# First expert layer with the weight blocks stationary, so that its output comes out transposed

### Which function is being tuned?

```python
gate_logits = jnp.einsum('bsd,ed->bse', x, gate_w)
top_v, top_i = jax.lax.top_k(gate_logits, TOP_K)          # TOP_K = 2
gates = jax.nn.softmax(top_v, axis=-1)
...
for e in range(NUM_EXPERTS):                              # 8
    h = jax.nn.relu(jnp.einsum('bsd,fd->bsf', x, w1[e]))  # 256 -> 1024
    y = jnp.einsum('bsf,df->bsd', h, w2[e])               # 1024 -> 256
    out = out + combine[..., e, None] * y
```

### What was edited?

The operands of the first layer are exchanged. A block of 128 columns of the expert's weights is stationary, and the 128 tokens of the tile move; PSUM then holds the layer's output transposed, features on partitions, as the second layer wants it. A tile has 16 triples of 128-column products (eight blocks of features, two chunks of D) in place of four triples of 512-column ones. The eight fp32 transposes, `hidden_sb` and its ReLU pass are gone: ScalarE applies the ReLU as it rounds the high part out of PSUM, and VectorE subtracts it from max(PSUM, 0) in one operation. `hT_sb` and its PSUM banks are now double, by the parity of the tile. `expert(j, 0)` returns, as before, views of `w_sb` whose offset is a register.

```diff
@@ -234,8 +234,8 @@
             return x_sb[:, a:a + 2 * n].rearrange("p (u n) d -> p u (n d)", u=2).bitcast(dt)
-        hT_sb, xg_sb, gT_sb, y_sb = lent(0, 2), lent(8, 1), lent(10, 1), lent(12, 1, F32)
-        hidden_sb = x_sb[:, 4:8, :].rearrange("p a b -> p (a b)")
+        hT_sb = [lent(0, 2), lent(4, 2)]
+        xg_sb, gT_sb, y_sb = lent(8, 1), lent(10, 1), lent(12, 1, F32)
         row_sb = sb("row_sb", [P, 2, 1], U32)
         grow_sb = sb("grow_sb", [P, 2, 1], U32)
         zero_sb = sb("zero_sb", [P, D])
@@ -245,7 +245,7 @@
         xT_ps, q_ps, qT_ps, att_ps = bank[6], (bank[7], bank[2]), bank[0], bank[1]
         aT_ps, o_ps, x2T_ps, lg_ps = bank[4], (bank[5], bank[1]), bank[2], bank[3]
         within_ps, total_ps, slots_ps = bank[6], bank[7], bank[0]
-        h_ps, hT_ps, gT_ps, y_ps = bank[0:2], bank[2:4], bank[4][:, :].bitcast(F16), bank[5:7]
+        hT_ps, gT_ps, y_ps = (bank[0:2], bank[2:4]), bank[4][:, :].bitcast(F16), bank[5:7]
         total_sq = {(0, E): bank[3], (E, 2 * E - 2): bank[6], (2 * E - 2, 2 * E): bank[3]}
@@ -595,10 +594,9 @@
                 e = pe.value_load(exp_i[0:1, col(j)], min_val=0, max_val=E - 1)
                 return split(layer * E + e)
-            def products(dst, parts, first, last):
-                (s_hi, s_lo), (m_hi, m_lo) = parts
+            def products(dst, stationary, moving, first, last):
+                (s_hi, s_lo), (m_hi, m_lo) = stationary, moving
                 nc.tensor.matmul(dst, s_hi, m_hi, start=first, stop=False)
                 nc.tensor.matmul(dst, s_hi, m_lo, start=False, stop=False)
                 return nc.tensor.matmul(dst, s_lo, m_hi, start=False, stop=last)
@@ -608,21 +606,20 @@
                 w = expert(j, 0)
                 wait(pe, gT_done, j + 1)
                 for half in range(2):
-                    wait(pe, relu_done, (j - 1) * 2 + half + 1)
-                    for c in range(DC):
-                        last = products(h_ps[half][:, :],
-                                        ([gT_sb[:, par, (i * DC + c) * P:(i * DC + c + 1) * P] for i in range(2)],
-                                         [part[:, c * F + half * 512:c * F + (half + 1) * 512] for part in w]),
-                                        c == 0, c == DC - 1)
+                    if live(j - 2, ST):
+                        wait(pe, hlo_done, (j - 2) * 2 + half + 1)
+                    for q in range(FC // 2):
+                        f = (half * (FC // 2) + q) * P
+                        for c in range(DC):
+                            last = products(hT_ps[par][half][:, q * P:(q + 1) * P],
+                                            [part[:, c * F + f:c * F + f + P] for part in w],
+                                            [gT_sb[:, par, (i * DC + c) * P:(i * DC + c + 1) * P] for i in range(2)],
+                                            c == 0, c == DC - 1)
                     last.then_inc(hps_done, 1)
             def step4(j, par):
-                for half in range(2):
-                    wait(pe, relu_done, j * 2 + half + 1)
-                    if live(j - 1, ST):
-                        wait(pe, hlo_done, (j - 1) * 2 + half + 1)
-                    transpose(hT_ps[half], hidden_sb[:, half * 512:(half + 1) * 512], 4, hTps_done)
                 if live(j + 1, ST):
                     layer1(j + 1, 1 - par)
                 if live(j + 2, ST):
@@ -632,9 +629,8 @@
                 for c in range(FC):
                     if c % 4 == 0:
                         wait(pe, hlo_done, j * 2 + c // 4 + 1)
-                    last = products(y_ps[par][:, 0:D],
-                                    ([hT_sb[:, part, c * P:(c + 1) * P] for part in range(2)],
-                                     [part[:, c * D:(c + 1) * D] for part in w]), c == 0, c == FC - 1)
+                    last = products(y_ps[par][:, 0:D], [hT_sb[par][:, part, c * P:(c + 1) * P] for part in range(2)],
+                                    [part[:, c * D:(c + 1) * D] for part in w], c == 0, c == FC - 1)
                 last.then_inc(yps_done, 1)
             rows_T(0, 0)
             rows_T(1, 1)
@@ -800,17 +796,13 @@
             act.wait_ge(gate_done, 1)
             def step4(j, par):
+                if live(j - 1, ST):
+                    wait(act, yps_done, j - 1)
                 for half in range(2):
                     wait(act, hps_done, j * 2 + half + 1)
-                    if live(j - 1, ST):
-                        wait(act, hTps_done, (j - 1) * 2 + half + 1)
-                    nc.scalar.activation(hidden_sb[:, half * 512:(half + 1) * 512], h_ps[half][:, :], ACT.Relu).then_inc(relu_done, 1)
-                for half in range(2):
-                    wait(act, hTps_done, j * 2 + half + 1)
-                    if live(j - 1, ST):
-                        wait(act, yps_done, j)
-                    nc.scalar.copy(hT_sb[:, 0, half * 512:(half + 1) * 512], hT_ps[half][:, :]).then_inc(hhi_done, 1)
+                    nc.scalar.activation(hT_sb[par][:, 0, half * 512:(half + 1) * 512], hT_ps[par][half][:, :],
+                                         ACT.Relu).then_inc(hhi_done, 1)
                 if live(j - 1, ST):
                     gated(j - 1, 1 - par)
@@ -1258,7 +1250,8 @@
                 for half in range(2):
                     a, b = half * 512, (half + 1) * 512
                     wait(dve, hhi_done, j * 2 + half + 1)
-                    nc.vector.tensor_tensor(hT_sb[:, 1, a:b], hT_ps[half][:, :], hT_sb[:, 0, a:b], ALU.subtract).then_inc(hlo_done, 1)
+                    nc.vector.scalar_tensor_tensor(hT_sb[par][:, 1, a:b], hT_ps[par][half][:, :], 0.0, hT_sb[par][:, 0, a:b],
+                                                   ALU.max, ALU.subtract).then_inc(hlo_done, 1)
                 if live(j + 2, ST):
                     rows_out(j + 2, par)
             rows_out(0, 0)
```

More of the change, by code:

```diff
@@ L302, in build @@
             sem(n) for n in ("grow_done", "row_done", "gTps_done", "gT_done", "hps_done"))
-        relu_done, hTps_done = sem("relu_done"), sem("hTps_done")
         hhi_done, hlo_done, yps_done, y_done, added, grow_first = (
```

### What did one profiled run look like?

How to read it: one execution, slowest core, us unless ns; L and a number is a source line. 1 busy time by engine, 2 the same in 40 slices (tenths; PEclk the granted TensorE clock), 3 DMA queues, 4 the chain that set the end, 5 groups by cost and what they waited for, 6 DMA issues and landing times. The chain is left out here.

```text
span 541.0 us, 10124 instructions
## 1 busy us (share of the span) xinstructions
PE 416.0 (77%) x2442; PEld 290.5 (54%) x2443; DVE 268.5 (50%) x779; ACT 256.7 (47%) x499; POOL 229.3 (42%) x281
## 2 busy tenths in 40 slices
PE   6787356766638699631159999999999999999990
PEld 2343244554425365431127777777777777777770
DVE  2698768788726588869922322222232222223220
ACT  1576635566665765566113444333444433444430
POOL 0444627656224344422432445444444544444431
PEclk9799755777658655555559999999999999999996
DMA  6788910011272111610011222222222223222211
GB/s 194 228 272 271 357 72 1 1 39 39 51 263 105 59 59 58 227 37 0 0 39 22 39 39 40 40 47 39 48 39 39 39 40 47 39 48 39 39 21 19
DMA packets 22579, 41.83 MB, mean 77 GB/s; under 512 B 3393, under 2 KB 17090, under 8 KB 21410
## 3 DMA queue, kind: packets, MB, share of 16 engines
q1 hardware_dynamic: 12770, 23.01, 12.7%
q0 software_dynamic: 7488, 10.23, 11.6%
q10 hardware_dynamic: 2304, 8.39, 4.9%
HBM read 29.95 MB, written 9.57 MB: 73 GB/s over the span
## 5 line engine op out<-in xcount | busy, mean ns | idle before, releaser
L602 PE MATMUL bank<-w_sb,x_sb 128*128 x468 | 145.2, 310 | 1.8 <-ACT x_sb L821 1.2
L603 PE MATMUL bank<-w_sb,x_sb 128*128 x468 | 145.2, 310 | 0.0
L604 PE MATMUL bank<-w_sb,x_sb 128*128 x468 | 145.2, 310 | 0.0
L1261 DVE TENSOR_TENSOR x_sb<-bank,x_sb 128x512 f16<-128x512 f32 x78 | 50.3, 686 | 131.5 <-ACT x_sb L813 131.4
L920 POOL DMA_INDIRECT out<-x_sb,row_sb x39 | 62.4, 1599 | 93.1 <-ACT x_sb L821 92.4
L813 ACT CAST x_sb<-bank 128x512 f16<-128x512 f32 x78 | 42.0, 588 | 100.6 <-PE bank L457 100.6
L807 ACT ACTIVATE x_sb<-bank 128x512 f32<-128x512 f32 x78 | 46.6, 597 | 61.0 <-PE bank L604 61.0
L604 PEld LDWEIGHTS bank<-w_sb,x_sb 128*128 128x128 f16 x468 | 46.0, 98 | 22.2 <-issue 1.0
L602 PEld LDWEIGHTS bank<-w_sb,x_sb 128*128 128x128 f16 x468 | 45.9, 98 | 20.1 <-issue 3.4
L603 PEld LDWEIGHTS bank<-w_sb,x_sb 128*128 128x128 f16 x468 | 45.9, 98 | 18.1 <-issue 0.8
L908 POOL DMA_INDIRECT x_sb<-x_rows,grow_sb x39 | 39.5, 1014 | 31.4 <-POOL grow_sb L906 31.4
(11 more groups left out here) (162 smaller groups left out, 705.0 us busy)
## 6 DMA issues: line engine op xcount, KB each, us to landing
w_sb<-in_w ACTq DMA_DIRECT2D x16, 512.0 KB, 4.4
w_sb<-in_w SPq DMA_DIRECT2D x8, 1024.0 KB, 7.0
x_sb<-in_ctxT SPq DMA_DIRECT2D x16, 128.0 KB, 3.5
w_sb<-in_xq SPq DMA_DIRECT2D x4, 512.0 KB, 5.6
x_sb<-in_xr SPq DMA_DIRECT2D x1, 2048.0 KB, 7.9
w_sb<-w_sb SPq DMA_DIRECT2D x16, 128.0 KB, 2.4
out<-wkv_sb SPq DMA_DIRECT2D x16, 128.0 KB, 1.7
x_rows<-vgb_sb SPq DMA_DIRECT2D x16, 128.0 KB, 1.8
```

Source lines behind the costliest of these rows:

```text
L602: nc.tensor.matmul(dst, s_hi, m_hi, start=first, stop=False)
L603: nc.tensor.matmul(dst, s_hi, m_lo, start=False, stop=False)
L604: return nc.tensor.matmul(dst, s_lo, m_hi, start=False, stop=last)
L1261: nc.vector.tensor_tensor(hT_sb[:, 1, a:b], hT_ps[half][:, :], hT_sb[:, 0, a:b], ALU.subtract).then_inc(hlo_done, 1)
```

### How fast was the old version?

| | before |
|---|---|
| median of 3 runs | 539.9 us (539.59 to 540.94) |
| span of the profiled execution | 541.0 us |
| TensorE matmul busy | 416.0 us (77%), 2442 instructions |
| TensorE weight load busy | 290.5 us (54%) |
| VectorE busy | 268.5 us (50%) |
| ScalarE busy | 256.7 us (47%) |
| GpSimd busy | 229.3 us (42%) |
| first layer and second layer together (L602, L603, L604) | 468 matmuls and 145.2 us busy on each line |
| fp32 transposes in the expert loop (L457, 128x128 f32 from `x_sb`) | 312 matmuls, 40.8 us busy |

### Did it help?

Change in run time: +14.8%.

The changed kernel took 619.25 us (median of 4 runs, 618.67 to 620.91) against 539.75 us of the kernel before in the same comparison: 1.148 times as long, 95% interval 1.145 to 1.151. The profiled execution took 619.14 us, its span is 616.9 us.

The account below looks back on a forecast made before the run. TensorE's instruction queue was to bound the tile: 6.0 us of address-bearing triples plus 2.5 to 3.1 us of the rest, 8.5 to 9.1 us against 5.5 of engine work; +2.45 us over some 38 tiles gave 632 us, range 602 to 668.

Parts of the forecast that it names:

- the array alone would gain from the change: Expert loop's first layer: 48 products of 128 columns stream as many columns as the 12, and the transposes' 0.87 us go.
- the address operations would set the pace of the first layer: First layer, TensorE's queue: a triple of 128 columns takes 0.165 us to stream but 0.25 us to issue.
- the rest of the queue: TensorE's queue, beside address operations: expert loads, semaphores, transposes and slack, of which 2.5 to 3.1 us a tile stay.
- The size: Expert loop: some 38 tiles at +2.45 us make +93 us, 632 us for the kernel.
- The other side: TensorE's queue: register operations overlap product issue or it runs ahead; tile about 5.5 us, kernel near 509; faster's chance 0.10.
- the gaps lower the granted clock: TensorE: gaps on the engine could lower its clock and push the time up; no size or separate chance given.

### Why was the prediction right?

The main cause is shown: TensorE's instruction queue, and no longer its array, sets the tile, because each weight block lies at an address given by a register (the expert's number), and working such an address out takes about 0.125 us in the queue. The change raised these address operations from 24 to 48 a tile, and the tile went from 6.3 to 8.5 us, the kernel from 539.75 to 619.25 us. A triple, below, is the three fp16 products that make up one float32 product; it needs two address operations.

- **That the array alone would gain from the change: right.** The prediction counted 48 products of 128 columns at 0.055 us each, no more than the 12 long ones, and the eight transposes' 0.87 us saved. With all first-layer weight blocks at a fixed offset, and everything else of the changed kernel in place, the 48 products ran in 2.68 us and the kernel took 525.3 us, 0.974 of the time before. So neither the fresh weight block for each product nor the exchange of the operands is slow. The Trainium skill, on the page "TensorE: Matmul & The Clock Gate", gives 55.6 ns from one 128-column product to the next at the high clock, in the section "Wait — 56ns, not 53.3ns?"; the 0.056 us here agree. The Trainium skill, on the same page in the section "Back-to-back issue gap", gives about 81 ns for such products in a sustained stream with weight loads; the 48 in a row here, 0.056 us apart, do not bear that out as a limit of the array.

- **That the address operations would set the pace of the first layer: right.** Two of them a triple, 0.25 us, were read from the second layer of the kernel before, where they hid behind 0.33 us of products. In the changed kernel a triple of 128-column products, 0.17 us of work for the array, repeats every 0.25 us. Taking away 16 of the 48 operations in two different ways, by fixed offsets for half the blocks and by one address for all three products of a triple, gave 538.8 and 540.2 us and the same tile, 6.44 us: 0.129 us less for each operation. Adding 24 to the kernel before, by cutting its long products in four with the operands left as they were, gave 638.9 us.

- **That the rest of the queue would stay and be paid in full: right.** The prediction left 2.5 to 3.1 us a tile for loads, semaphores and transposes beside 6.0 us of address operations. Measured, 8.51 - 48 x 0.125 = 2.5 us are left. This part shows on the timeline as two gaps a tile, some 0.70 us ahead of the second layer, and 0.43 or 0.95 us in turn ahead of the first layer; the longer one holds the loop's branch. One load of an expert's number taken out of it, so that the first layer went by the number of the tile before, gave 589.4 us: 0.74 us a tile.

- **The size: high by 13 us.** The prediction took +2.45 us a tile, close to the middle of its range for the queue (8.5 to 9.1 us, less the 6.31 before), over 38 tiles: +93 us and 632 us in all. The steady tile grew by 2.2 us, and the kernel lost 79.5. The term that was mis-sized is the rest of the queue, which came out at the low end, 2.5 us. Some of the queue's 6.3 us before was slack: cutting the long products of the kernel before in four, which adds 24 operations or 3.0 us, made its tile only 2.65 us longer. And the transposes' own issue went away: that kernel, with the same 48 operations and the transposes still in it, has a tile of 8.93 us, 0.42 us more than the changed one. The other part of the miss is the count: 38 tiles at 2.2 us would be 84 us, but from the first tile's row transposes to the last tile's the loop grew by 78.0 us, or some 35 steady tiles' worth, and by 1.1 us behind them. So the first and last tiles, which are not steady, grew less.

- **The other side, 509 us if the queue ran far enough ahead: it did not happen.** Even with the first layer's address operations gone the tile was 6.03 us and not 5.5, since the queue then came late with the load of the next expert's number, which starts only 0.8 to 0.9 us ahead of the product that needs it. Nor did the gaps lower the granted clock, as the prediction held possible: it is 1.00 from 300 to 500 us in both kernels.

The longer of the two alternating tiles, 8.64 us against 6.30, is made up so: the first layer +1.53 us, gaps of the array +1.65, the second layer +0.03, the transposes -0.87. The other takes 8.37 us.

### What carries over to other kernels?

Before cutting products shorter, count the distinct register-given addresses in a tile and compare their time in the engine's queue (0.125 us each here) with the array's time; the profile's busy row hardly shows it (it still stood at 8 of 10), the queue's register operations and the idle time that "issue" ends do. The operand with a fixed address could be cut short here without loss, 48 products in 2.68 us; the one behind a register wants long products, so with weights chosen at run time the side that streams 512 columns for one address was the cheap one. And once the queue is the limit, what is in it counts, however well it was hidden before: a load of a register cost 0.74 us a tile, and the gap that holds the loop's branch was 0.5 us longer than the one without.

### What did the runs show of the hardware?

An address operation is recorded with 46 ns, yet they follow each other at about 0.125 us, with one product or two between them; removing 16 of them from the queue-bound kernel saved 0.129 us each, so the distance and not the recorded duration is the price. What fills the rest of that distance is not shown. The price falls due once for each distinct address: with one address for all three products of a triple, 48 weight loads still went by a register, and a triple took 0.17 us. Loading an expert's number into a register is recorded with 0.30 us and cost 0.74 us a tile, with the register operation and the bounds check behind it. And 48 weight loads of 128x128 fp16, one ahead of each 128-column product and all at fixed addresses, were hidden entirely at 0.056 us a product, though each is recorded with 0.10 us.
